# Feed-forward weight pieces by contraction rows in five stagings, and the last batch's shared chunks last

**Profile.** How to read it: one execution, slowest core, us unless ns; L and a number is a source line. 1 busy time by engine, 2 the same in 40 slices (tenths; PEclk the granted TensorE clock), 3 DMA queues, 4 the chain that set the end, 5 groups by cost and what they waited for, 6 DMA issues and landing times.

```text
span 182.3 us, 3698 instructions; the slowest of 8 cores (179.8 to 182.3 us)
## 1 busy us (share of the span) xinstructions
PE 163.6 (90%) x1244; PEld 155.9 (86%) x1244; DVE 99.1 (54%) x292; ACT 99.0 (54%) x298; POOL 110.9 (61%) x144
## 2 busy tenths in 40 slices
PE   0998757877896999999999999999999999999982
PEld 0985547866795899999999999999999999999982
DVE  2059482758569444775856684654274742454511
ACT  2248993697973322998816766574136343333330
POOL 8448237079999553779664054575718776739580
PEclk9999997899999699999999999999999999999999
DMA  5894116900000140000036000000601006001001
GB/s 105 246 317 162 31 39 184 349 24 0 4 0 0 45 191 2 0 5 2 0 52 240 1 0 4 2 0 4 222 11 36 25 2 234 0 12 46 4 0 58
DMA packets 6093, 12.11 MB, mean 66 GB/s; under 512 B 693, under 2 KB 3900, under 8 KB 5564
## 3 DMA queue, kind: packets, MB, share of 16 engines
q1 hardware_dynamic: 6076, 11.88, 20.3%
HBM read 10.47 MB, written 1.08 MB: 63 GB/s over the span
## 4 chain that ended last, share of the span: by engine, by line
PE 72%; DVE 7%; ACT 6%; SPq 5%; issue 5%; DMA 3%; POOL 2%; ACTq 0%; DVEq 0%; POOLq 0%
PE ps_gu L444 26%; PE ps_d L466 12%; PE ps_c L376 11%; SPq L228 5%; PE ps_c L395 4%; PE ps_s L344 3%; PE ps_a L315 3%; PE ps_d L307 3%; PE ps_b L363 3%; DMA x<-in_x 1%; POOL h L933 1%; PE ps_a L407 1%; POOL hf L928 1%; ACT qs L548 1%; DMA vbd<-vn 1%
## 5 line engine op out<-in xcount | busy, mean ns | idle before, releaser
L933 POOL TENSOR_TENSOR h<-hf,h 128x256 fp32r<-128x256 f32 x40 | 29.1, 736 | 25.0 <-ACT h L611 24.9
L444 PE MATMUL ps_gu<-x2T,wg 128*128 128x256 f32 x240 | 36.4, 287 | 0.3 <-issue 0.3
L444 PE MATMUL ps_gu<-x2T,wu 128*128 128x256 f32 x240 | 35.3, 282 | 0.0
L466 PE MATMUL ps_d<-wd,h 128*128 128x256 f32 x240 | 34.0, 285 | 0.5 <-POOL h L933 0.4
L444 PEld LDWEIGHTS ps_gu<-x2T,wg 128*128 128x128 f32 x240 | 31.6, 188 | 0.7 <-issue 0.5
L558 ACT ACTIVATE pr<-ps_s,mx 128x77 f32<-128x77 f32 x128 | 30.8, 349 | 2.5 <-DVE mx L702 2.4
L444 PEld LDWEIGHTS ps_gu<-x2T,wu 128*128 128x128 f32 x240 | 31.6, 188 | 0.0
L466 PEld LDWEIGHTS ps_d<-wd,h 128*128 128x128 f32 x240 | 30.6, 189 | 0.9 <-ACT h L611 0.8
L928 POOL TENSOR_TENSOR hf<-hf,ffn_whole 128x256 f32<-128x256 f32 x32 | 23.3, 736 | 8.3 <-DVE hf L803 6.3
L376 PE MATMUL ps_c<-vbd,pT 128*128 128x136 f32 (+1 forms) x160 | 22.9, 303 | 4.7 <-DMA vbd<-vn 3.0
L376 PEld LDWEIGHTS ps_c<-vbd,pT 128*128 128x128 f32 (+1 forms) x160 | 21.7, 209 | 5.7 <-issue 3.2
(11 more groups left out here) (106 smaller groups left out, 233.6 us busy)
## 6 DMA issues: line engine op xcount, KB each, us to landing
ffn_whole<-coef_scratch SPq DMA_DIRECT2D x4, 1024.0 KB, 5.3
ffn_whole<-in_wg SPq DMA_DIRECT2D x2, 640.0 KB, 7.2
ffn_whole<-in_wu SPq DMA_DIRECT2D x2, 640.0 KB, 8.7
ffn_whole<-in_wd SPq DMA_DIRECT2D x2, 640.0 KB, 9.6
x<-in_x SPq DMA_DIRECT2D x4, 256.0 KB, 3.2
out<-x SPq DMA_DIRECT2D x4, 256.0 KB, 2.9
wk<-in_wk SPq DMA_DIRECT2D x1, 256.0 KB, 4.5
wq<-in_wq SPq DMA_DIRECT2D x1, 256.0 KB, 4.9
```

Source lines behind the costliest of these rows:

```text
L444: last = mm(ps_gu[:, n_ch % 2, at:at + S], w2[:, w, k, m * P:(m + 1) * P], x2T[:, b % 2, a, k], start=(n == 0), stop=(n == 3 * KD - 1))
L466: last = mm(ps_d[:, t * D:(t + 1) * D], h2[:, n_ch % HBUF, a, t * P:(t + 1) * P], wd[:, w, m], start=(m == 0 and n == 0 and t == 0), stop= ...
L933: G.tensor_tensor(h2[:, n_ch % HBUF, 1], hf[:, n_ch % HBUF], f32(h2[:, n_ch % HBUF, 0]), ALU.subtract).then_inc(f_hlo, 1)
```

**Old kernel.**

- Median of three runs: 184.74 us (184.41 to 185.25)
- Profiled execution: 184.46 us; span of the slowest core 182.3 us
- TensorE matmul busy: 163.6 us (90%)
- GpSimd, VectorE, ScalarE busy: 110.9, 99.1, 99.0 us
- Chain that ended last: TensorE 72%, VectorE 7%, ScalarE 6%, SyncE's queue 5%
- First issue of the spread of the values (chain of waits): 17.39 us
- `wk<-in_wk`, issue to landing: 4.5 us

**Reference program.**

```python
x = x + tanh(g_xattn) * xattn(layernorm(x), ctx, ctx)      # x: 32 x 256 x 256, ctx: 32 x 77 x 128, 16 heads of 16
x = x + tanh(g_ffn) * ffn(layernorm(x))

def xattn(q, k, v):
    qh, kh, vh = heads(q @ Wq + bq), heads(k @ Wk + bk), heads(v @ Wv + bv)
    attn = softmax(qh @ kh.T / sqrt(16))
    return join(attn @ vh) @ Wo + bo

def ffn(x):                                                # 8 experts of width 128, shared width 256
    shared_out = (silu(x @ shared_gate) * (x @ shared_up)) @ shared_down
    p = softmax(x @ router); coef = p where among the top 2, else 0
    out_e = (silu(x @ gate[e]) * (x @ up[e])) @ down[e]
    return sum_e coef[e] * out_e + shared_out
```

**Patch.** The pieces are cut differently: wg and wu by their two groups of contraction rows (all columns each), wd in two halves of its chunks as before. There are five stagings, and the sixth piece goes into the first staging after VectorE has subtracted it; SyncE waits for that. The spread of the values is issued after five pieces instead of three. `hf` moves into the staging room. The zero tile for the warm-up matmuls, 42 instead of 48, is cleared ahead of the first statistics, and wv is loaded before wq. The first gate_up waits for all four pieces of wg and wu, the first gate_tanh for all six. In batch 3 the eight experts come first and the two shared chunks last; the low parts of its last two chunks are made on VectorE; its two row tiles are summed in separate banks, added and stored one by one, while the other batches are now added by tiles and stored whole. The call lists of all engines have a new order; only parts of them are shown.

```diff
-N_WHOLE = 6
+N_WHOLE = 5
...
+def column_of(b, m):
+    return (m + NSH) % NCH if b == B - 1 else m
+
+
+def lo_on_dve(n_ch):
+    return n_ch >= NCH * B - NSH
...
-        room = ffn_whole[:].rearrange("p n w -> p (n w)")
-        coef_rows = [room[:, n * 3 * FW:n * 3 * FW + E * S].rearrange("p (e s) -> p e s", e=E) for n in range(2)]
+        coef_rows = ffn_whole[:].rearrange("p n w -> p (n w)")[:, 0:2 * E * S].rearrange("p (b e s) -> p b e s", b=2, e=E)
         coef_dram = nc.dram_tensor("coef_scratch", (B, E * S), F32, kind="Internal").ap()
 
-        chunk_room = room[:, E * S:3 * FW]
+        chunk_room = ffn_whole[:].rearrange("p n w -> p (n w)")[:, 2 * E * S:]
         th, sg, gs = (chunk_room[:, n * 2 * S:(n + 1) * 2 * S].rearrange("p (c s) -> p c s", c=2) for n in range(3))
-        hf = sb("hf", [P, HBUF, S])
+        hf = chunk_room[:, 6 * S:(6 + HBUF) * S].rearrange("p (c s) -> p c s", c=HBUF)
...
+        def d_cols(b, t):
+            return ps_s[:, 0, 0:D] if b == B - 1 and t else ps_d[:, t * D:(t + 1) * D]
...
-        ffn_pieces = []
-        for h in range(2):
-            at = slice(h * half * P, (h + 1) * half * P)
-            ffn_pieces += [(w_in[:, :, at], w[:, 0, :, at], w[:, 1, :, at]) for w_in, w in ((wg_in, wg), (wu_in, wu))]
-            n = h * half
-            ffn_pieces += [(flat(wd_in[:, n:n + half]), flat(wd[:, 0, n:n + half]), flat(wd[:, 1, n:n + half]))]
-
-        def whole(n):
-            return ffn_whole[:, n] if n % 3 == 2 else ffn_whole[:, n].rearrange("p (k f) -> p k f", k=KD)
-
+        ffn_pieces = [(w_in[:, k], w[:, 0, k], w[:, 1, k]) for w_in, w in ((wg_in, wg), (wu_in, wu)) for k in range(KD)]
+        ffn_pieces += [(flat(wd_in[:, n:n + half]), flat(wd[:, 0, n:n + half]), flat(wd[:, 1, n:n + half]))
+                       for n in range(0, NCH, half)]
...
+            sp.dma_start(wv[:], wv_in).then_inc(l_wv, 16)
             sp.dma_start(wq[:], wq_in).then_inc(l_wq, 16)
-            sp.dma_start(wv[:], wv_in).then_inc(l_wv, 16)
             sp.dma_start(bo_gained[:], bo_in).then_inc(l_bo, 16)
             load_batch(1)
             sp.dma_start(wo[:], wo_in).then_inc(l_wo, 16)
             sp.dma_start(wr_whole[:], wr_in).then_inc(l_wr, 16)
             for n, (src, _, _) in enumerate(ffn_pieces):
-                if n == 3:
+                if n == N_WHOLE:
                     spread_values()
                     for b in range(2, B):
                         load_batch(b)
-                sp.dma_start(whole(n), src).then_inc(l_ffn[n], 16)
+                    sp.wait_ge(w_flo_dve, 1)
+                sp.dma_start(ffn_whole[:, n % N_WHOLE], src).then_inc(l_ffn[n], 16)
...
+                    sp.wait_ge(w_flo_dve, len(DVE_PIECES))
+                    sp.wait_ge(w_flo_pool, len(ffn_pieces) - len(DVE_PIECES))
+                elif b > 1:
+                    sp.wait_ge(f_hc, E * (b - 1))
+                sp.dma_start(coef_rows[:, b % 2].rearrange("p e s -> p (e s)"),
+                             coef_dram[b:b + 1, :].partition_broadcast(P)).then_inc(l_coef[b % 2], 16)
+
+            def store(b):
+                if b < B - 1:
+                    sp.wait_ge(f_acc, TPB * (b + 1))
+                    sp.dma_start(out[b].rearrange("(t p) d -> p t d", p=P), x1[:, b]).then_inc(st_out, 16)
                 else:
-                    sp.wait_ge(f_hc, E * (b - 1))
-                sp.dma_start(coef_rows[b % 2].rearrange("p e s -> p (e s)"),
-                             coef_dram[b:b + 1, :].partition_broadcast(P)).then_inc(l_coef[b % 2], 16)
-
-            def store(b):
-                sp.wait_ge(f_acc, b + 1)
-                sp.dma_start(out[b].rearrange("(t p) d -> p t d", p=P), x1[:, b]).then_inc(st_out, 16)
+                    for t in range(TPB):
+                        sp.wait_ge(f_acc, TPB * b + t + 1)
+                        sp.dma_start(out[b, t * P:(t + 1) * P], x1[:, b, t]).then_inc(st_out, 16)
 
             spread_coefs(0)
             for b in range(B):
                 if b + 1 < B:
                     spread_coefs(b + 1)
                 store(b)
-            sp.wait_ge(st_out, 16 * B)
+            sp.wait_ge(st_out, 16 * (B - 1 + TPB))
...
-                        pe.wait_ge(w_flo_dve, 1)
-                        pe.wait_ge(w_flo_pool, 1)
+                        pe.wait_ge(w_flo_dve, len(DVE_PIECES))
+                        pe.wait_ge(w_flo_pool, 2 * KD - len(DVE_PIECES))
                         pe.wait_ge(w_bsum, 1)
-                if n_ch == half:
-                    pe.wait_ge(w_flo_pool, 4)
                 if n_ch > 1:
                     pe.wait_ge(f_h, n_ch - 1)
+                c = column_of(b, m)
                 for w2, at in ((wg, 0), (wu, S)):
                     n = 0
                     for k in range(KD):
                         for a, w in PARTS:
-                            last = mm(ps_gu[:, n_ch % 2, at:at + S], w2[:, w, k, m * P:(m + 1) * P], x2T[:, b % 2, a, k],
+                            last = mm(ps_gu[:, n_ch % 2, at:at + S], w2[:, w, k, c * P:(c + 1) * P], x2T[:, b % 2, a, k],
                                       start=(n == 0), stop=(n == 3 * KD - 1))
                             n += 1
                 last.then_inc(f_gu, 1)
@@ -456,44 +467,49 @@
 
                 n_ch = NCH * b + m
                 pe.wait_ge(f_hhi, n_ch + 1)
-                pe.wait_ge(f_hlo, n_ch + 1)
+                pe.wait_ge(*halved(n_ch))
                 if b == 0 and m in (0, half):
-                    pe.wait_ge(w_flo_pool, 5 if m else 2)
+                    pe.wait_ge(w_flo_pool, 2 * KD - len(DVE_PIECES) + 1 + m // half)
                 if m == 0 and b > 0:
-                    pe.wait_ge(f_acc, b)
+                    pe.wait_ge(f_acc, TPB * b)
+                if m == 0 and b == B - 1:
+                    pe.wait_ge(a_exp, NSTEP * B)
                 for t in range(TPB):
                     for n, (a, w) in enumerate(PARTS):
-                        last = mm(ps_d[:, t * D:(t + 1) * D], h2[:, n_ch % HBUF, a, t * P:(t + 1) * P], wd[:, w, m],
-                                  start=(m == 0 and n == 0 and t == 0), stop=(m == NCH - 1 and n == 2),
+                        last = mm(d_cols(b, t), h2[:, n_ch % HBUF, a, t * P:(t + 1) * P], wd[:, w, column_of(b, m)],
+                                  start=(m == 0 and n == 0 and (t == 0 or b == B - 1)), stop=(m == NCH - 1 and n == 2),
                                   skip_group_check=True)
-                last.then_inc(f_y, 1)
-
-            keep_warm(48); keys(0); keys(1); turn_x(0); values(0); keys(2); queries(0); keys(3); values(1)
-            scores(0, 0); scores(0, 1); bias_through_wo(); scores(0, 2); scores(0, 3); turn_x(1); turn_p(0, 0, 0)
+                    if n_ch == NCH * B - 1:
+                        last.then_inc(f_ylast, 1)
+                if n_ch < NCH * B - 1:
+                    last.then_inc(f_y, 1)
+
+            keep_warm(42); keys(0); values(0); turn_x(0); keys(1); values(1); queries(0); keys(2); keys(3)
+            scores(0, 0); scores(0, 1); bias_through_wo(); scores(0, 2); turn_x(1); scores(0, 3); turn_p(0, 0, 0)
             scores(0, 4); turn_p(0, 0, 1); scores(0, 5); turn_p(0, 0, 2); queries(1); scores(0, 6); scores(0, 7)
-            attend(0, 0); turn_p(0, 1, 0); scores(1, 0); turn_p(0, 1, 1); turn_p(0, 1, 2); scores(1, 1)
-            attend(0, 1); scores(1, 2); scores(1, 3); turn_o(0); out_proj(0); scores(1, 4); turn_p(1, 0, 0)
-            scores(1, 5); turn_p(1, 0, 1); turn_p(1, 0, 2); attend(1, 0); turn_x2(0); scores(1, 6)
...
-                    act.wait_ge(w_flo_dve, 1)
-                    act.wait_ge(w_flo_pool, 2)
+                    act.wait_ge(w_flo_dve, len(DVE_PIECES))
+                    act.wait_ge(w_flo_pool, len(ffn_pieces) - len(DVE_PIECES))
...
+            keys_hi(0); norm(0); values_out(0); values_out(1); keys_hi(1); norm(1); queries_hi(0, 0)
+            queries_hi(0, 1); keys_hi(2); queries_hi(0, 2); keys_hi(3); wr_hi(); queries_hi(0, 3); exps(0, 0)
+            exps(0, 1); weights_hi(0); gains_tanh(); exps(0, 2); exps(0, 3); probs_out(0, 0); exps(0, 4)
+            exps(0, 5); weights_hi(1); queries_hi(1, 0); queries_hi(1, 1); exps(0, 6); queries_hi(1, 2)
+            exps(0, 7); probs_out(0, 1); weights_hi(2); queries_hi(1, 3); bias_gained_out(); exps(1, 0)
+            exps(1, 1); weights_hi(3); weights_hi(4); attended_out(0); exps(1, 2); exps(1, 3); weights_hi(5)
...
+            def invariants():
+                V.memset(nought[:], 0.0).then_inc(w_nought, 1)
+                V.memset(eps[:], EPS).then_inc(w_zero, 1)
+                V.memset(half_neg[:], -0.5).then_inc(w_zero, 1)
+                V.memset(minus[:], -1.0).then_inc(w_zero, 1)
+
             def norm_stats(b):
+                if b == 0:
+                    invariants()
...
-                    dve.wait_ge(f_hlo, n_ch - HBUF + 1)
+                    dve.wait_ge(*halved(n_ch - HBUF))
```

(138 more changed lines are left out.)

94 lines of the change are left out of this document (20 added, 74 removed).

**Effect.** The edit saved 0.84% of the run time.

The changed kernel takes 183.35 us (182.93 to 183.50) against 184.74 us, each a median of five runs: ratio 0.9916, interval 0.9894 to 0.9938, so 1.4 us faster where 7.2 were forecast. The profiled execution took 183.50 us, its slowest core 181.4 us.

What follows compares the result with a forecast made beforehand. TensorE was taken to bound the kernel from 60 us on, so time could come only from front and tail: 184.7 minus 5.5 minus 1.7, about 177.5 us, range 173.5 to 182.

Steps and rivals of the forecast that it cites:

- the front: Before TensorE is saturated: earlier warm-up, values' spread and weight splits bring the first gate matmul near 43 to 44 us, saving 5 to 6.
- the end: Tail after the last down matmuls: waits mostly go, half the addition is hidden, last store halved; 1.5 to 2 us less.
- the landed values: Before the first attend: the values' spread, issued from about 12 us instead of 17.4, ends near 23 to 24 us.
- room for the splits: Before the first gate matmul: weight pieces split earlier in GpSimd's idle time, bringing that matmul from 49.32 to 43 to 44 us.
- Real work starts about 2 us earlier: At the start: zero tile cleared first, 42 warm-up matmuls end near 5.5 us, key weights land near 7.5 us.
- The other side: Front: sixth piece waits for a staging and, with earlier splits, delays exponentials some 8 us, giving 186 us; chance of slower 0.07.

**Why the prediction was wrong about the front and right about the end.**

The forecast was 177.5 us: 5 to 6 us from the front, up to the first gate matmul, and 1.5 to 2 us from the end. Measured were 183.35 us. The direction held through the end; the front, the larger term, lost 1 us: the first gate matmul, which was to come at 43 or 44 us instead of 49, came at 50.25 us (median of the cores; 49.2 before).

**Main cause.** The first attend came 2 us earlier, and one placement took these 2 us back. The new lists put VectorE's subtraction for the first weight piece, two operands in SBUF, into a stretch in which GpSimd runs such instructions back to back. There it took 3.74 us instead of 1.48, held up the low parts of the queries, left TensorE idle for 2.3 us, and after that idle time seven of eight cores were granted half the clock, so that the output projection took up to 3.79 us instead of 1.99. With the subtraction moved some 7 us ahead and nothing else changed, it took 1.48 us, the first gate came at 48.2 us, and the kernel took 181.24 us, ratio 0.978 to the kernel before against 0.992 for the change as made. That one placement is worth 2 us by the medians, 2.6 by the ratios, of the 5.9 us that were missed. How much of it is the wait and how much the clock was not separated; on the one core that kept full clock the way from the first attend to the first gate took 22.7 us, on the others 23.2 to 24.2.

The page "SBUF — State Buffer" of the Trainium skill, section "SBUF: two separate sides", says that VectorE, with two inputs in SBUF, and GpSimd take one pair of ports as an exclusive lock, and that the later one stands until the other's instruction ends. The traces agree: VectorE's 3.73 us are about its own 1.48 and the 2.4 us that were left of GpSimd's subtraction; GpSimd's addition behind it took 2.52 us instead of 1.26; and when GpSimd's order was swapped, VectorE took 1.48 us in the same late place while GpSimd paid instead.

**The step that failed.** The prediction took the first attend to follow the landed values, at 23 to 24 us, counted GpSimd's idle time before 40 us as room for the splits, and so took 5 to 6 us off the first gate. It missed three things.

First, TensorE's wait for the values was 3.0 us, and no more than that could come out of it. In the kernel before:

```profile
28.42 3.52 PE L376 MATMUL ps_c<-vbd,pT 128*128 128x136 f32 x20 [3.01 <-DMA vbd<-vn]
```

After the change this wait is gone, and the attend comes in its turn behind the exponentials, while ScalarE is full from 18 to 32 us. It starts 13.1 us after the projection of the queries (before 15.9 us, the wait included), and that projection started 0.8 us later. So it came at 26.45 us instead of 28.5.

Second, room on one engine is not room on the pair. With GpSimd's order swapped so that VectorE went first, the gap turned up some 10 us later as a 3 us wait for a normalisation, and the kernel took 184.09 us.

Third, each list runs in order, and the splits now stand ahead of what the first gate needs. In every kernel and core here the first gate comes 4.7 to 5.3 us after GpSimd takes up the second normalisation. The statistics for it lie ready, until GpSimd comes to them, for 1.2 us in the kernel before, 0.4 us in the kernel after (where they come late themselves), 2.1 us with the subtraction moved, 3.95 us with GpSimd's order swapped, and 4.4 us when two roundings on ScalarE were moved behind the attention's copy, which made the kernel slower, 181.79 against 180.63 us. From the first attend to the first gate it took 20.7 us before (19.8 on the three cores whose clock did not fall on the way), 23.8 after, and 21.5 with the subtraction moved. So splitting earlier shortened nothing there: of the 1.7 us between 19.8 and 21.5, about 0.9 are this wait on GpSimd, and 0.85 are TensorE's longer wait for ScalarE's copy ahead of the output projection (1.5 instead of 0.7 us), behind two roundings of pieces. With the warm-up lengthened too, the best first gate was 47.0 us. No run put the normalisation ahead of the splits, so what that would give back is open.

**The start.** "Real work starts about 2 us earlier" held for the keys alone (1.7 us by the medians, 9.65 to 7.95 us), and seven cores soon fell to half clock, after the warm-up had ended 2.4 to 3.2 us before their first key matmul. The projection of the queries started later, at 12.9 to 14.5 us instead of 11.9 to 13.8. The new list of ScalarE has the copy of the keys ahead of batch 0's normalisation, so the normalised rows start later, at 9.5 us instead of 6.8 (medians); on the slowest cores, before and after:

```profile
6.84 1.09 ACT L524 ACTIVATE xh<-x,shift,rstd 128x256 f32<-128x256 f32 x2 [4.82 <-POOL shift L882]
...
9.96 1.08 ACT L540 ACTIVATE xh<-x,shift,rstd 128x256 f32<-128x256 f32 x2
```

A warm-up long enough to reach the keys kept full clock but gave only 183.13 us: TensorE then waited 0.7 us for these rows, and the keys themselves started 1 us later. So this gap was real, but filling it in this way was worth 0.2 us by the medians, 0.65 by the ratios. The page "TensorE: Matmul & The Clock Gate" of the Trainium skill, Part 1, says that half rate is the default state and activity releases it; in the rows the clock was 0.50 at 8 to 12 us after the gap, and 1.00 in the run whose warm-up filled it.

**The end.** 1.5 to 2 us were forecast, and this term held: the kernel before with the change's end alone took 183.52 us, 1.7 us less, and from the last gate chunk to the end 8.0 us instead of 10.2, of which 0.72 is one down product that moved ahead. In the kernel's time all of the measured gain can be had from the end alone, and the front and the stagings together gave nothing.

**The other side.** The prediction's rival was that the sixth piece, which ScalarE and GpSimd meet in order, and the earlier splits hold up the exponentials by some 8 us, for 186 us. The sixth piece did not decide: its subtraction ended at 52.18 us on the slowest core, before the first gate chunk was done. But work met in order on ScalarE and GpSimd is what held the front, by less than the rival said.
